# Transposing a two-layer kernel's second gates as f32r halves, and moving the first layer's gates to another PSUM bank

### Which function is being tuned?

```python
def _L1_ffn_ref(x, base_W, gate_W, lora_A, lora_B):
    base = xf @ base_W.T
    logits = xf @ gate_W.T
    top_vals, top_idx = jax.lax.top_k(logits, TOP_K)          # 2 of 28
    top_probs = jax.nn.softmax(top_vals / TEMP, axis=-1)
    gate_full = zeros((N, N_EXPERTS)).at[arange(N)[:, None], top_idx].add(top_probs)
    h = jnp.einsum('nd,erd->ner', xf, lora_A)
    h = h * (gate_full * SCALING)[:, :, None]
    lora_out = jnp.einsum('ner,eor->no', h, lora_B)
    out = base + lora_out
x = x + _L0_ffn_ref(_L0_cond_ref(x, cond_128, ...), ...)      # first layer
x = x + _L1_ffn_ref(_L1_cond_ref(x, cond_128, ...), ...)      # second layer
```

### What does the change do?

The second layer's gates are split before the transpose, ScalarE writing `g1_hi` and VectorE `g1_lo`, and each half is transposed by two f32r products with the rounded identity, into its own quarter of the bank `p_t`. The copies out of PSUM stay two, and VectorE's is now a plain copy. The first layer's gates are transposed into the convolution's bank `p_cv` instead of `p_t`, and the sums `p_rs1`, which the kernel computes once, move from `p_cv` to `p_t`. The diff, cut to its core:

```diff
+        g1_hi = sb("g1_hi", [P, 2, K1], f32r)
+        g1_lo = sb("g1_lo", [P, 2, K1], f32r)
-        p_g1t = p_t[0:K1, 0:2 * P].rearrange("p (a n) -> p a n", a=2)
-        p_g0t = p_t[0:K0, 2 * P:3 * P]
+        p_g1t_hi = p_t[0:K1, 0:2 * P].rearrange("p (a n) -> p a n", a=2)
+        p_g1t_lo = p_t[0:K1, 2 * P:4 * P].rearrange("p (a n) -> p a n", a=2)
+        p_g0t = p_cv[0:K0, 0:P]
...
-                    nc.scalar.copy(g1t_hi[:], p_g1t).then_inc(g1t_hi_done, 1)
+                    nc.scalar.copy(g1t_hi[:], p_g1t_hi).then_inc(g1t_hi_done, 1)
...
                 if t.live() and not at(s, 1) and not at(s, 2):
                     u_high(t, "a")
+                if (s + -LAG).live():
+                    after(act, g1_done, s, -LAG)
+                    after(act, g1_beta_done, s, -LAG)
+                    after(act, g1_tr, s, -LAG - 1)
+                    if at(s, LAG):
+                        act.wait_ge(g1_padded, 1)
+                    nc.scalar.copy(g1_hi[:], g1[:]).then_inc(g1_hi_done, 1)
...
                     after(dve, g1t_hi_done, s, -3)
-                    V.tensor_tensor(g1t_lo[:], p_g1t, g1t_hi[:].bitcast(f32), ALU.subtract).then_inc(g1t_lo_done, 1)
+                    V.tensor_copy(g1t_lo[:], p_g1t_lo).then_inc(g1t_lo_done, 1)
...
                 if not early and (s + UA).live():
                     u_low(s + UA, "b")
+                if (s + -LAG).live():
+                    after(dve, g1_hi_done, s, -LAG)
+                    after(dve, g1_tr, s, -LAG - 1)
+                    V.tensor_tensor(g1_lo[:], g1[:], g1_hi[:].bitcast(f32), ALU.subtract).then_inc(g1_lo_done, 1)
+                if not early and (s + UA).live():
                     u_low(s + UA, "a")
                 if not early and s.live():
                     residual(s)
...
+                        pe.wait_ge(rsw0_done, 1)
+                    after(pe, c1_tr, v, -LAG)
                     mm(p_g0t, g0s[:], ident_r[:], start=True, stop=True).then_inc(g0_tr, 1)
...
                 def transpose_g1(v):
 
-                    after(pe, g1_done, v)
-                    after(pe, g1_beta_done, v)
+                    after(pe, g1_hi_done, v)
                     after(pe, g1t_lo_done, v, -1)
                     if at(v, 0):
-                        pe.wait_ge(g1_padded, 1)
+                        pe.wait_ge(rs1_done, 1)
                     for a in range(2):
-                        last = nc.tensor.transpose(p_g1t[:, a, :], g1[:, a, :], ident[:])
+                        mm(p_g1t_hi[:, a, :], g1_hi[:, a, :], ident_r[:], start=True, stop=True)
+                    after(pe, g1_lo_done, v)
+                    for a in range(2):
+                        last = mm(p_g1t_lo[:, a, :], g1_lo[:, a, :], ident_r[:], start=True, stop=True)
                     last.then_inc(g1_tr, 1)
```

More of the change, by code:

```diff
@@ L279, in build @@
         gate_a_done, gate_b_done, gate_done, g1_done, g1_beta_done = sem("gate_a_done"), sem("gate_b_done"), sem("gate_done"), sem("g1_done"), sem("g1_beta_done")
+        g1_hi_done, g1_lo_done = sem("g1_hi_done"), sem("g1_lo_done")
         g1_tr, g1t_hi_done, g1t_lo_done = sem("g1_tr"), sem("g1t_hi_done"), sem("g1t_lo_done")
@@ L315, in build @@
         p_am, p_att, p_beta0 = p_t[:, 0:MK], p_t[0:MK, P:2 * P], p_t[:, 2 * P:2 * P + NT]
-        p_beta1, p_rsw0, p_rs1, p_rsw1 = p_cv[:, 0:NT], p_cv, p_cv[:, 0:H1N], p_cv[0:1, :]
+        p_beta1, p_rsw0, p_rs1, p_rsw1 = p_cv[:, 0:NT], p_cv, p_t[:, 0:H1N], p_cv[0:1, :]
         def by_phases(a):
@@ L471, in step @@
                         pool.wait_ge(beta1_done, 1)
-                    after(pool, g1_tr, v, -1)
+                    after(pool, g1_lo_done, v, -1)
                     pool.tensor_copy(g1[:, 1, 0:1], beta1[:, bass.ds(v.n(), 1)]).then_inc(g1_beta_done, 1)
@@ L868, in step @@
                     after(dve, h1_done, v)
-                    after(dve, g1_tr, v, -1)
+                    after(dve, g1_lo_done, v, -1)
                     V.tensor_tensor(g1[:, :, 1:K1].rearrange("p a (e r) -> p a e r", r=R),
```

### Where does the old version spend its time?

One profiled execution on the slowest core, in us unless ns is written; L12 is line 12 of the kernel. 1 busy time (PEld: TensorE's weight loads), 2 busy tenths in 40 slices (PEclk: granted clock), 3 DMA queues, 4 the chain that ended last, 5 costly groups with the idle time before them and its releaser, 6 DMA issues.

```text
span 390.4 us, 9569 instructions
## 1 busy us (share of the span) xinstructions
PE 377.5 (97%) x3187; PEld 330.3 (85%) x3187; DVE 283.6 (73%) x973; ACT 121.4 (31%) x378; POOL 33.9 (9%) x111
## 2 busy tenths in 40 slices
PE   5999999999999999999999999999999999999876
PEld 4889878888988888889888888898888888978664
DVE  4567997777877767778777767787777777778754
ACT  6245533223332233223322332233323322222210
POOL 5327400000000000000000000000000000000000
PEclk9999999999999999999999999999999999999999
DMA  7767545677776656777766656777666566676651
GB/s 230 231 182 189 137 106 152 167 175 171 180 188 145 150 157 160 171 180 170 187 151 148 161 156 166 188 162 188 152 150 162 160 159 161 136 164 162 138 108 54
DMA packets 70716, 62.97 MB, mean 161 GB/s; under 512 B 3823, under 2 KB 53199, under 8 KB 70570
## 3 DMA queue, kind: packets, MB, share of 16 engines
q1 hardware_dynamic: 70696, 62.74, 65.4%
q10 hardware_dynamic: 2, 0.00, 0.0%
HBM read 45.69 MB, written 16.91 MB: 160 GB/s over the span
## 4 chain that ended last, share of the span: by engine, by line
PE 84%; DVE 7%; DMA 5%; issue 1%; SPq 1%; ACT 1%; DVEq 0%
PE p_chy L903 13%; PE p_chy L897 13%; PE p_chy L898 13%; PE p_u L897 9%; PE p_u L903 9%; PE p_u L898 8%; PE p_chy L1033 7%; PE p_t L1046 3%; DMA win<-x_scratch 3%; PE p_y L897 2%; PE p_y L898 2%; PE p_y L903 2%; DMA w_sb<-in_w 1%; DMA x_scratch<-x 1%; DVE xt_lo L624 1%
## 5 line engine op out<-in xcount | busy, mean ns | idle before, releaser
L897 PE MATMUL p_u<-w_hi,xt_hi 128*128 128x256 f32 (+1 forms) x256 | 70.4, 302 | 2.4 <-DVE w_lo L643 2.4
L898 PE MATMUL p_u<-w_lo,xt_hi 128*128 128x256 f32 (+1 forms) x256 | 68.2, 293 | 0.0
L783 DVE STREAM_TRANSPOSE c<-p_chy 128x512 f32<-128x512 f32 x32 | 22.9, 717 | 55.3 <-PE p_chy L1033 54.9
L503 ACT CAST u_hi<-p_u 128x256 fp32r<-128x256 f32 x64 | 24.8, 388 | 103.9 <-PE p_u L903 103.8
L897 PEld LDWEIGHTS p_u<-w_hi,xt_hi 128*128 128x128 f32 x256 | 49.2, 192 | 3.5 <-DVE w_lo L643 1.8
L545 ACT CAST g1t_hi<-p_t 113x256 fp32r<-113x256 f32 x32 | 12.0, 374 | 125.2 <-PE p_t L1046 125.2
L898 PEld LDWEIGHTS p_u<-w_lo,xt_hi 128*128 128x128 f32 x256 | 49.4, 193 | 0.0
L897 PE MATMUL p_chy<-w_hi,c_hi 128*128 128x512 f32 x124 | 49.3, 397 | 0.0
L898 PE MATMUL p_chy<-w_lo,c_hi 128*128 128x512 f32 x124 | 48.8, 394 | 0.0
L903 PE MATMUL p_u<-w_hi,xt_lo 128*128 128x256 f32 (+1 forms) x256 | 43.7, 293 | 0.6 <-DVE xt_lo L624 0.6
L1033 PEld LDWEIGHTS p_chy<-win,wc_sb 96*32 96x32 f32 x1024 | 26.0, 109 | 14.5 <-issue 10.1
(11 more groups left out here) (169 smaller groups left out, 750.4 us busy)
## 6 DMA issues: line engine op xcount, KB each, us to landing
win<-x_scratch SPq DMA_DIRECT2D x96, 256.0 KB, 4.4
x_scratch<-x SPq DMA_DIRECT2D x32, 260.0 KB, 2.1
xt_sb<-in_xt SPq DMA_DIRECT2D x32, 256.0 KB, 5.2
x_sb<-in_x SPq DMA_DIRECT2D x32, 256.0 KB, 5.1
out<-y_sb SPq DMA_DIRECT2D x32, 256.0 KB, 4.5
w_sb<-in_w SPq DMA_DIRECT2D x4, 256.0 KB, 5.0
w_sb<-in_w SPq DMA_DIRECT2D x1, 1024.0 KB, 9.0
a_sb<-in_a SPq DMA_DIRECT2D x1, 504.0 KB, 3.9
```

The source lines that it names most:

```text
L503: nc.scalar.copy(u_hi[:, t.mod(4), cols], p_u[:, banks]).then_inc(u_hi_done[half], 1)
L783: V.transpose(c1[:], p_cv).then_inc(c1_tr, 1)
L897: mm(psum, lhs_hi, rhs_hi, start=start and n == 0, stop=False)
L898: mm(psum, lhs_hi, rhs_lo, start=False, stop=False)
```

### How fast was the old version?

| | before |
|---|---|
| time, median of 3 runs (lowest to highest) | 393.35 us (392.85 to 394.61) |
| the profiled execution: its time, its span | 392.44 us, 390.4 us |
| TensorE matmuls (PE) busy | 377.5 us, 97% |
| TensorE weight loads (PEld) busy | 330.3 us, 85% |
| VectorE (DVE) busy | 283.6 us, 73% |
| ScalarE (ACT) busy | 121.4 us, 31% |
| share of PE in the chain that ended last | 84% |

### What was expected?

The prediction took TensorE, 97% busy, to bound the kernel. Its terms, 5.6 + 3.0 + 1.0 = 9.6 us on 393.35 us, gave 402.9 us, set to 402.5 us for likely overlap at the end; range 398.0 to 405.0 us.

### Faster or slower?

The edit cost 2.4% of the run time.

| | before | after |
|---|---|---|
| time, median of 10 runs each on the same chips | 394.27 us (392.62 to 395.43) | 404.08 us (400.96 to 405.5) |
| ratio to before, 95% interval | 1 | 1.0244 [1.0213, 1.0275] |
| the profiled execution: its time, its span | 392.44 us, 390.4 us | 403.05 us, 401.0 us |
| PE, PEld, DVE, ACT busy, us | 377.5, 330.3, 283.6, 121.4 | 385.3, 338.2, 297.9, 131.3 |

What follows compares the result with a forecast made beforehand.

Steps and rivals of the forecast that it cites:

- The terms for the middle: Middle steps, TensorE: four f32r transposes cost 0.20 us more than two, +5.6 us over 28 steps at the full pace.
- for the last tile: Last tile: ScalarE's copy and the subtraction come between gates and transposes, less what overlaps, +1.0 us.
- the term for the last steps: Last steps: VectorE's residual waits for the split, 0.87 us later in three steps and 0.4 us in one more, +3.0 us.
- The split is hidden in the middle, and so are the banks.: Middle steps: the split, about 0.4 us on ScalarE and 0.4 us on VectorE, is hidden, and so are the new banks.

### Why was the prediction right?

The prediction said 402.5 us, 9.15 us over the 393.35 us of before; measured were 404.08 against 394.27 us, 9.8 us over. Direction and size hold. The terms for the middle and for the last tile hold; the term for the last steps had its mechanism right and its way of counting wrong, and the start and the clock were missed.

**The main cause** is that a product as small as these transposes costs TensorE its weight load, not its moving columns or its type, and the change doubled the number of such products from two to four on an engine with no slack. The weight loads around the transposes took 0.39 us instead of 0.20 us, and the middle step grew from 11.12 to 11.305 us; 25 such steps are 4.6 of the 10.6 us between the spans. With the two f32 transposes merely issued twice and nothing else changed, the kernel took 400.43 us (ratio 1.0192 of the whole 1.0244), the step 11.34 us. With the split kept but two transposes again, the step was 11.12 us and the ratio 1.0059.

- *"Four transposes cost 0.20 us more than two, +5.6 us over 28 steps."* Held: 0.19 us, which makes 4.6 us over the 25 steps that ran undisturbed; the transposes of the other steps are part of the stretches at the start and the end. The clue was in the profile of before: two f32 products started as close together as f32r ones with 36 columns near the start of the kernel (0.10 and 0.11 us), so there was nothing for f32r to save. The Trainium skill, TensorE: Matmul & The Clock Gate, section LDWEIGHTS (loading the stationary operand), gives the load as its columns divided by 1.2 in ns; an estimate by it is 94 ns for 113 columns and 107 ns for 128. The traces agree, with 0.10 and 0.11 us.
- *"The split is hidden in the middle, and so are the banks."* Held: with the split kept and two transposes the middle step was 11.12 us, and with only the banks changed the time was 394.94 against 395.02 us.
- *"In the last steps the residual comes 0.87 us later, in three steps and 0.4 us in one more: +3.0 us."* (The terms given for it, 0.39 + 0.4 + 0.4 - 0.31, make 0.88.) The delay held: 0.84 us (1.15 instead of 0.31 us after the gates), and with the low half computed behind the residual the last four distances between convolutions fell from 38.58 to 35.84 us, some 0.9 us of it by a faster read of windows. The counting did not hold. The residual that feeds a convolution starts before the convolution one step earlier (365.21 and 365.35 us in the changed kernel), and its gates come 7.8 us after the convolution two steps earlier, without the split (350.29 to 358.14 us) and with it (354.79 to 362.60 us, with two transposes). So the delay is paid once in two steps: 0.84 us x 4 / 2 = 1.7 us, an estimate, and 1.8 us were measured with the split kept and two transposes.
- **What else is in the last four distances.** They grew by 4.31 us in the changed kernel. Besides the 1.8 us of the split there are 0.5 us for the doubled transposes (34.76 against 34.27 us when these alone were doubled) and about 1.2 us for the clock at its lower level for 6.8 us, which the prediction didn't have: the last windows had landed at 384.4 us and the convolution ran at 385.60 us. The last read of windows took 6.2 us to land where it took 5.3 us before, which is about the 0.8 us that is left. That the term of +3.0 us came within 1.3 us of the measured 4.31 us is in part luck, since it was counted too high for the split and left the others out.
- *"The last tile: +1.0 us."* Held in size: 1.07 us from the last convolution to the end. The first transpose started 0.41 us later after the gates than before, and the second pair waited again, for the low half.
- **Missed:** 0.65 us at the start. The second distance between convolutions grew from 12.14 to 12.97 us, of which 0.19 us is the transposes. ScalarE's new copy stands in its queue ahead of the rounding of the second layer's low-rank weights, and TensorE waits 0.58 us for these once. Both other kernels with the split show the wait, 0.71 us with two transposes and 0.54 us with the low half behind the residual, and the two without the split don't. That the order in ScalarE's queue is the reason is read from the traces; the copy was not moved to test it.

The errors partly cancel: the middle was 1.0 us less than its term, since the first and last steps are no middle steps, and the start, the clock and the last read of windows were more.

### What carries over to other kernels?

To see what a small matmul costs, measure from the start of its weight load to the start of the next one. If products of other types and widths show the same distance, then a cheaper type buys nothing, and splitting a value before its transpose doubles the bill. Work that hides in the middle of a pipeline is paid where the pipeline drains, though not in every step: 0.84 us more ahead of the residual cost 1.8 us over four steps here, since the residual is due two steps behind the convolution that holds it up. Put a new operation behind whatever starts a round trip through DRAM (here that took the 1.8 us away again), and look in each queue at what a new wait now holds up.

### What did the runs show of the hardware that was not expected?

- An f32 transpose of 128 x 113 by the transpose instruction costs TensorE 0.105 us in a row of four (0.42 us), an f32r product with the identity 0.098 us (0.39 us). The Trainium skill, TensorE: Matmul & The Clock Gate, section Back-to-back issue gap, says that the spacing in a stream of loads and matmuls is set by both of them. Here it is the load: products with 36 moving columns came no closer together (0.11 us, with 128 columns of weights).
- The granted clock fell to the lower level (1.2 GHz) between 377 and 378 us in the changed kernel, after a wait of 2.12 us that ended at 375.82 us, and with the low half behind the residual between 376 and 377 us, after waits of 1.59 us (to 374.20 us) and 0.46 us. With the split kept and two transposes it fell between 382 and 383 us, after a wait of 1.89 us that ended at 381.71 us. With the transposes merely issued twice it stayed at 1.00 after a wait of 1.84 us ahead of the last convolution. What decides between these stays open. It isn't what makes the kernel slow: among the profiled runs of the changed kernel, one with a mean clock of 1.000 has a span of 402.1 us and one with 0.983 a span of 399.0 us, and the kernel before had 390.4 us at 1.000.
- A store to DRAM and the windows read behind it varied. In the changed kernel the convolution at 375.82 us came 10.61 us after its residual began (365.21 us), the one before it, at 365.35 us, 9.15 us after its own (356.20 us). The store took 4.0 us from issue to landing against 2.1 us, and the reads behind it landed 0.5 us sooner. With the low half behind the residual the store of the same step took 3.7 us; in the other four kernels that store took 2.1 us. The late store made most of the wait of 2.12 us, but it did not itself delay the last convolution, whose windows landed at 384.4 us by way of the next store.
